# Linear attention: half of the queries' feature map from GpSimd to VectorE, and a group's sums moved ahead of statistics

### Which function is being tuned?

```python
q, k, v = split(_ln_t(t) @ W.T + b)          # 128 channels each
q = jax.nn.elu(q) + 1.0                       # = min(exp(q), 1) + relu(q)
k = jax.nn.elu(k) + 1.0
kv_cum = jnp.cumsum(jnp.einsum('bti,btj->btij', k, v), axis=1)
k_cum = jnp.cumsum(k, axis=1)
num = jnp.einsum('bti,btij->btj', q, kv_cum)
den = jnp.einsum('bti,bti->bt', q, k_cum)[..., None] + 1e-06
t = t + num / den
```

### Which lines change?

GpSimd makes only the first 256 of a group's 512 queries. VectorE makes the other 256 with one instruction, `combine_half`, right after its `combine` of the keys and ahead of the outputs; a new semaphore `q_ready_v` tells of them. The sums of a group come ahead of the statistics of the group before. In the last step the sums come ahead of the outputs as well, and the fourth product of keys and values, whose sum nothing reads, and that sum are left out.

```diff
@@ -925,6 +925,8 @@
             qk_made = sem("qk_made")
             qk_read = sem("qk_read")
             q_ready = sem("q_ready")
+            q_ready_v = sem("q_ready_v")
+            HALF = G // 2
             k_ready = sem("k_ready")
             v_made = sem("v_made")
             v_ready = sem("v_ready")
@@ -980,11 +982,11 @@
 
                         pool.wait_ge(qk_read, g * 2 + 3)
                         pool.sem_inc(clip_begun, 1)
-                        nc.gpsimd.tensor_scalar(expo[:, s, 0, :], expo[:, s, 0, :], 1.0, None, ALU.min)\
+                        nc.gpsimd.tensor_scalar(expo[:, s, 0, 0:HALF], expo[:, s, 0, 0:HALF], 1.0, None, ALU.min)\
                             .then_inc(clipped, 1)
                         pool.wait_ge(clipped, g)
                         wait(pool, n_made, g)
-                        nc.gpsimd.tensor_tensor(qk_t[:, s, 0, :], expo[:, s, 0, :], relu[:, s, 0, :], ALU.add)\
+                        nc.gpsimd.tensor_tensor(qk_t[:, s, 0, 0:HALF], expo[:, s, 0, 0:HALF], relu[:, s, 0, 0:HALF], ALU.add)\
                             .then_inc(q_ready, 1)
 
                     def step(g, s):
@@ -1028,6 +1030,7 @@
                             turn_z(g + 1, 1 - s)
                         pe.wait_ge(w_masked, g + 1)
                         pe.wait_ge(q_ready, g + 3)
+                        pe.wait_ge(q_ready_v, g + 3)
                         pe.wait_ge(k_ready, g + 3)
                         for i in range(TG):
                             t = slice(i * 128, (i + 1) * 128)
@@ -1049,7 +1052,8 @@
                         if not is_last(g):
                             make_v(1 - s)
                         pe.wait_ge(k_out2, g + 2)
-                        for i in range(TG):
+
+                        for i in range(TG - 1 if is_last(g) else TG):
                             if i == TG - 1 and not is_first(g):
 
                                 pe.wait_ge(res_ready, g * TG - (TG - 2))
@@ -1059,7 +1063,7 @@
 
                     def outputs(g, s):
                         pe.wait_ge(w_masked, g + 2)
-                        pe.wait_ge(kv_step, g * (TG + 1) + (TG + 1))
+                        pe.wait_ge(kv_step, g * (TG + 1) + (TG if is_last(g) else TG + 1))
                         pe.wait_ge(res_ready, g * TG + 1)
                         for i in range(TG):
                             nc.tensor.matmul(n_bank(i), weights[:, s, i, :], v_one[:, s, i, :], start=True, stop=False)
@@ -1091,6 +1095,8 @@
                         for m, bank, free in ((0, ps_q, q_ready), (1, ps_k, k_ready)):
                             act.wait_ge(qk_made, g * 2 + (m + 1))
                             act.wait_ge(free, g + 1)
+                            if m == 0:
+                                act.wait_ge(q_ready_v, g + 1)
                             nc.scalar.activation(expo[:, s, m, :], bank[:], ACT.Exp, bias=attn_bqk[:, m:m + 1])
                             nc.scalar.activation(relu[:, s, m, :], bank[:], ACT.Relu, bias=attn_bqk[:, m:m + 1])\
                                 .then_inc(qk_read, 1)
@@ -1136,6 +1142,7 @@
                     dve.sem_inc(w_masked, 1)
                     dve.sem_inc(res_ready, 1)
                     dve.sem_inc(k_ready, 2)
+                    dve.sem_inc(q_ready_v, 2)
                     nc.vector.memset(kv[:, 1, TG, :], 0.0).then_inc(kv_zeroed, 1)
                     dve.wait_ge(kv_zeroed, 1)
 
@@ -1145,6 +1152,13 @@
                         nc.vector.scalar_tensor_tensor(out=qk_t[:, s, 1, :], in0=expo[:, s, 1, :], scalar=1.0,
                                                        in1=relu[:, s, 1, :], op0=ALU.min, op1=ALU.add)\
                             .then_inc(k_ready, 1)
+
+                    def combine_half(g, s):
+
+                        dve.wait_ge(n_made, g)
+                        nc.vector.scalar_tensor_tensor(out=qk_t[:, s, 0, HALF:G], in0=expo[:, s, 0, HALF:G], scalar=1.0,
+                                                       in1=relu[:, s, 0, HALF:G], op0=ALU.min, op1=ALU.add)\
+                            .then_inc(q_ready_v, 1)
 
                     def values(g, s):
                         dve.wait_ge(v_made, g + 1)
@@ -1180,22 +1194,28 @@
                         nc.vector.tensor_tensor(weights[:, s], ps_w[:],
                                                 tri[:].unsqueeze(1).broadcast_to([128, TG, 128]), ALU.mult)\
                             .then_inc(w_masked, 1)
-                        if not is_last(g):
+                        if is_last(g):
+                            sums(g, s, TG - 1)
+                            outputs(g - 1)
+                            statistics(g - 1)
+                        else:
                             combine(g + 1, 1 - s)
-                        if not is_first(g):
-                            outputs(g - 1)
-                        if not is_last(g):
+                            combine_half(g + 1, 1 - s)
+                            if not is_first(g):
+                                outputs(g - 1)
                             values(g + 1, 1 - s)
-                        if not is_first(g):
-                            statistics(g - 1)
-
+                            sums(g, s, TG)
+                            if not is_first(g):
+                                statistics(g - 1)
+
+                    def sums(g, s, n):
                         dve.wait_ge(kv_made, g + 1)
                         nc.vector.tensor_copy(kv[:, s, 0, :], kv[:, 1 - s, TG, :]).then_inc(kv_step, 1)
-                        for i in range(TG):
+                        for i in range(n):
                             dve.wait_ge(kv_step, g * (TG + 1) + (i + 1))
                             nc.vector.tensor_tensor(kv[:, s, i + 1, :], kv_bank(i), kv[:, s, i, :], ALU.add)\
                                 .then_inc(kv_step, 1)
-                        dve.wait_ge(kv_step, g * (TG + 1) + (TG + 1))
+                        dve.wait_ge(kv_step, g * (TG + 1) + (n + 1))
 
                     def new_batch():
 
@@ -1208,6 +1228,7 @@
                         nc.vector.scalar_tensor_tensor(out=qk_t[:, 0, 0, :], in0=expo[:, 0, 0, :], scalar=1.0,
                                                        in1=relu[:, 0, 0, :], op0=ALU.min, op1=ALU.add)\
                             .then_inc(q_ready, 1)
+                        dve.sem_inc(q_ready_v, 1)
                         combine(0, 0)
                         values(0, 0)
```

### Where does the old version spend its time?

The page is one execution under the profiler, slowest core; times in us unless marked ns, Lnnn a source line. Parts: engine busy times, 40 slices in busy tenths (PEclk is TensorE's granted clock), DMA queues, the critical chain, the costliest instruction groups (busy, mean ns, idle before and its releaser), DMA issues. The chain is left out here.

```text
span 449.3 us, 17343 instructions
## 1 busy us (share of the span) xinstructions
PE 394.6 (88%) x6743; PEld 321.2 (71%) x6743; DVE 287.1 (64%) x1298; ACT 288.4 (64%) x685; POOL 174.6 (39%) x282
## 2 busy tenths in 40 slices
PE   5999974799999999997847999999999559889996
PEld 3666643678888888886725888888888534379996
DVE  2842223588998899897554686778677868701334
ACT  3565533778787787877437767676766137757664
POOL 8592704454555545452002343333434058400000
PEclk9999995999999999999859999999999959969999
DMA  8965557466565656564200011111010163000324
GB/s 227 268 159 163 183 185 197 104 157 142 130 152 121 160 115 159 125 147 111 57 0 2 26 38 32 41 29 49 23 47 23 48 230 168 1 0 1 140 93 141
DMA packets 81094, 47.13 MB, mean 105 GB/s; under 512 B 22096, under 2 KB 76816, under 8 KB 80800
## 3 DMA queue, kind: packets, MB, share of 16 engines
q1 hardware_dynamic: 79648, 45.96, 37.3%
q0 software_dynamic: 1408, 0.71, 1.1%
HBM read 29.34 MB, written 17.08 MB: 103 GB/s over the span
## 5 line engine op out<-in xcount | busy, mean ns | idle before, releaser
L854 ACT ACTIVATE probs<-probs,negmax 128x140 f32<-128x140 f32 x256 | 84.0, 400 | 34.9 <-DVE negmax L793 34.9
L793 DVE CUSTOM_DVE_ANT_0 probs<-ps_s,bias_tab 128x140 f32<-128x140 f32 x256 | 59.5, 298 | 9.4 <-PE ps_s L730 9.2
L983 POOL TENSOR_SCALAR expo<-expo 128x512 f32<-128x512 f32 x15 | 22.3, 1487 | 75.5 <-ACT relu L1095 75.5
L730 PE MATMUL ps_s<-k_now,q_now 32*32 32x140 f32 x2048 | 37.0, 301 | 8.9 <-POOL q_now L618 6.8
L627 POOL COPY probs_rest<-probs 128x80 f32<-128x80 f32 x64 | 16.2, 253 | 73.4 <-ACT probs L854 73.4
L1481 DVE TENSOR_TENSOR res<-ps_a,chunked 128x256 f32<-128x256 f32 x32 | 13.6, 425 | 38.0 <-PE ps_a L1371 38.0
L1365 PE MATMUL ps_r<-z_t,wn_t 128*128 (+1 forms) x176 | 35.8, 286 | 0.8 <-ACT wn_t L1427 0.8
L730 PEld LDWEIGHTS ps_s<-k_now,q_now 32*32 32x32 f32 x2048 | 23.9, 105 | 16.9 <-issue 10.3
L753 PE MATMUL ps_o<-v_main,main_t 124*32 124x33 f32 x2048 | 31.6, 196 | 4.5 <-issue 4.5
L801 DVE COPY main_t<-ps_key 124x512 f32<-124x512 f32 x32 | 22.1, 691 | 20.8 <-PE ps_key L697 19.4
L697 PE MATMUL ps_key<-ident,probs 128*124 128x128 f32 x256 | 35.0, 282 | 0.0
(11 more groups left out here) (175 smaller groups left out, 1075.7 us busy)
## 6 DMA issues: line engine op xcount, KB each, us to landing
v_main<-v_windows SPq DMA_DIRECT2D x32, 528.0 KB, 4.0
v_windows<-v_tok SPq DMA_DIRECT2D x32, 132.0 KB
res<-in_x SPq DMA_DIRECT2D x16, 256.0 KB, 5.5
t_map<-res SPq DMA_DIRECT2D x16, 256.0 KB, 2.3
chunked<-t_map SPq DMA_DIRECT2D x2, 2048.0 KB, 9.9
out<-res SPq DMA_DIRECT2D x7, 512.0 KB, 2.7
v_windows<-v_tok SPq DMA_DIRECT2D x32, 99.0 KB
v_rest<-v_windows SPq DMA_DIRECT2D x128, 16.5 KB, 3.3
```

The lines of the kernel that those rows point to most:

```text
L730: last = nc.tensor.matmul(ps_s[h][j * Q:(j + 1) * Q, g * KEYS:(g + 1) * KEYS], q_now[hd, 1 - s, at, :], k_now[hd, 1 - s, :, at * QC:at * Q ...
L793: nc.vector.tensor_tensor_reduce(out=probs[:, n % 2, g, h, :], in0=ps_s[h][:, g * KEYS:(g + 1) * KEYS], in1=bias_tab[:, rows, g, h, :], sc ...
L854: last = nc.scalar.activation(probs[:, n % 2, g, h, :], probs[:, n % 2, g, h, :], ACT.Exp, bias=negmax[:, n % 2, g, h:h + 1], scale=-1.0)
L983: nc.gpsimd.tensor_scalar(expo[:, s, 0, :], expo[:, s, 0, :], 1.0, None, ALU.min)\
```

### How long did it take before?

| | us |
|---|---|
| median of 3 executions | 452.0 |
| lowest and highest | 451.88, 452.98 |
| the profiled execution, its own time | 451.14 |
| its span in the trace | 449.3 |
| busy in the span: TensorE matmul | 394.6 |
| busy in the span: VectorE | 287.1 |
| busy in the span: ScalarE | 288.4 |
| busy in the span: GpSimd | 174.6 |

### Faster or slower?

Run time went up by 2.8%.

| | us |
|---|---|
| before, median of 4 executions | 452.49 |
| after, median of 4 executions (464.93 to 466.71) | 465.61 |
| ratio after to before | 1.0285, 95% interval 1.0247 to 1.0324 |

The change makes the kernel slower by 13.1 us. These are lines of the page of the profile after; the last two are groups of instructions with mean ns of one and the idle time before them.

What follows compares the result with a forecast made beforehand. The prediction took a closed chain through the shared bank, without slack, to bound the middle steps. It summed 452.0 + 5.3 (VectorE's half) - 0.2 (last step) = 457.1 us, range 454.5 to 459.0 us.

Steps and rivals of the forecast that it cites:

- what bounds a step: Middle steps: a closed chain without slack; TensorE's fourth product waits until VectorE has read the fourth output from the shared bank.
- the cost of VectorE's half: Middle steps, between keys and denominators: VectorE's 256 queries add 0.38 us in each of 14 steps, 5.3 us.
- what halving GpSimd's work does: Middle steps: buys nothing, since GpSimd's add ends at 289.94 and the weights' product needing it starts at 290.50.
- the order gives nothing that can be measured: Sums ahead of statistics: nothing back in middle steps; 0 to 0.5 us gained in the last step.
- VectorE's own row of work: Last step: VectorE's statistics, layer norm and final outputs in one row use up TensorE's some 0.5 us earlier start.
- the way to faster: Middle steps: late sums and queries pace the loop; each of 14 gains about 0.15 us, 450 us; chance of faster 0.06.

### Why was the prediction wrong?

The direction was right, and so was the path through which the change acts. The price of VectorE's half was not: the prediction left out that GpSimd's add holds this half up, and that made more than half of the loss. Forecast were 457.1 us, within 454.5 to 459.0, and 465.61 us were measured.

- **Right: what bounds a step.** The prediction said that the step is a closed chain without slack: relu of the keys, VectorE's combine, the outputs that free the shared bank, TensorE's fourth product, and the next q product behind it. With GpSimd's add held back behind the half, with all queries on VectorE, and with the change as it is, the denominators start 0.33, 0.60 and 0.87 us later behind the combine of the keys than before, and the step is longer by 0.34, 0.61 and 0.88 us.
- **Wrong: the cost of VectorE's half.** The prediction took the half as half of a 512-wide combine of 0.69 us with a fixed part, 0.38 us, and so 14 x 0.38 = 5.3 us. In the changed kernel it took 0.95 us and put the denominators back by 0.87 us, 14 x 0.87 = 12.2 us. The 0.38 us (of which 0.03 us for a fixed part came from no row) is about what it costs with GpSimd's add out of the way: with GpSimd's add told to wait for it, the instruction took 0.42 us, the denominators moved by 0.33 us, and the kernel took 456.9 us, 4.3 us over before. The main cause of the measured loss is thus in two parts: about 0.33 us a step for the half's own time on the chain, and about 0.54 us a step for which GpSimd's add kept it from running, together 12.2 of the 13.1 us. In the traces the 14 steps are 12.3 us longer. With the halving alone, sums and statistics in the old order, the kernel took 465.35 us, against 465.61 us with the whole change, so the halving carries the loss.
- **Wrong by omission: what halving GpSimd's work does.** The prediction said that it buys nothing in a middle step, because the queries are ready in time. That holds (in the changed kernel TensorE's product that needs them starts 2.0 us behind the last of them), but it moved GpSimd's add to an earlier time, and this did worse than nothing. Before, GpSimd's min over 512 columns ran from 287.11 to 288.59, so the add started at 288.67, when VectorE's two-operand combine (288.10 to 288.79) was nearly over and only instructions with one operand in SBUF followed. With 256 columns the min ends at 285.59, before the combine of the keys starts at 285.74. The add then waits for nothing but TensorE's outputs and is recorded from 286.05, in the middle of that combine. It goes ahead of the half, which is queued behind the combine, and holds it up nearly until its own recorded end at 287.02; the half ends at 287.30. With all queries on VectorE, twice the width and no GpSimd, the same place in the chain cost 0.60 us in place of 0.87, and the kernel took 460.65 us.
- **Why the two wait for each other.** The Trainium skill, "SBUF — State Buffer", section "Who interferes with whom", states that a VectorE instruction with two SBUF inputs contends with a GpSimd instruction that reads SBUF. Section "Summary: rules for kernel authors" of the same page of the Trainium skill adds that the one which issues second is blocked until the first is done. For the add and the half the traces agree: the 256-wide half took 0.95 us beside the add and 0.42 us without it, and the add 0.97 us behind the combine and 0.72 us by itself; if each needs its time alone once it is let in, it was let in 0.13 to 0.14 us ahead of the recorded end of the other. For another pair they do not (GpSimd's min, last section). That both instructions read two tensors from SBUF can be read from the code; that the add comes up ahead of the half takes the times of the trace as well. No run here changed where the operands lie, so the runs show that the two wait for each other, and the reason is the one that the Trainium skill gives.
- **Right: the order gives nothing that can be measured.** The sums ahead of the statistics were forecast to give nothing in the middle steps, and the last step to gain 0 to 0.5 us. With the new order alone the kernel took 452.75 us against 452.61 us, and its 14 steps 104.35 us against 104.41. A gain of up to 0.5 us in the last step lies inside the interval of some 1.4 us to either side. In the trace of the changed kernel TensorE reached the last outputs 0.4 us sooner, where 0.5 was forecast, but ran them at a granted clock of 0.55 in place of 0.74, and the denominators behind them came 0.5 us later. The prediction had no term for that clock. The reason that it gave, VectorE's own row of work, is seen with all queries on VectorE, where the clock was 0.78: there the denominators follow VectorE's layer norm without a gap.
- **Rightly set aside: the way to faster.** That late sums or late queries pace the loop was given 450 us; the order alone, which brings the sums forward, moved nothing, and the queries were no limit, as said above.

### What carries over to other kernels?

Before work is shared between VectorE and GpSimd, look at what both do in the same microsecond: two instructions, one on each engine, that each read two tensors from SBUF may run one after the other, and then a half can take longer than the whole (0.95 us for 256 columns, 0.68 us for 512). Shortening work that is off the path moves the instruction behind it to an earlier time, so ask what it will then stand beside. If the split is kept, one wait that lets the instruction of the chain go first gave back 8.7 of 13.1 us here; but work added to a closed chain costs its time in each step, and no kernel here with work added there was as fast as the one before.

### What did the runs show of the hardware that was not expected?

- VectorE's `scalar_tensor_tensor` with both tensors in SBUF and GpSimd's `tensor_tensor` on SBUF waited for each other in every middle step: the half ended about 0.28 us behind the end of the add, and the add took 0.25 us longer when it came up during the combine of the keys.
- Not every pair does so. With the new order alone, GpSimd's min over 512 columns (288.33 to 289.81) overlapped the combine of the keys (from 289.32) by 0.49 us in the trace, and the combine took 0.69 us, the same as in the changed kernel, where the min was over before it. By the Trainium skill, "SBUF — State Buffer", section "Who interferes with whom", the two contend, since the min reads SBUF; here the combine was not lengthened, and the measurement decides for this pair, with the reserve that spans on GpSimd are rough. The kernel before shows the same overlap (min until 288.59, combine from 288.10, 0.69 us). Whether that lies in the `tensor_scalar` form, its writing in place or its recorded span was not tried.
- VectorE's outputs, with one operand in PSUM and one in SBUF, were not held: 0.35 us beside GpSimd's add before, and 0.35 us in the kernel after, where no add runs beside them.
